# Normalising two batches ahead, first maxima in two halves, and one buffer shared across stages

## The diff under test

Four edits.

1. The squares, norm and normalised rows of batch 1 are made before the projections of batch 0, and those of batch b+2 at the end of batch b (they were those of batch b+1, in the middle of batch b). The loops over batches are written out.
2. The loads of the first three head groups of softmax attention are issued one by one between the projections' stores. Before, all three came together, ahead of the last batch's stores.
3. The maxima of the very first head group are negated, transposed, copied and sent in two halves (rows 0 to 511, then 512 to 1023), the first half before the last four units of that group.
4. `qf` is allocated for the whole program. The projections' `part` and `xnT`, the output stage's inputs and the experts' row buffers are now views of it. The output stage's first inputs are loaded during softmax's last batch.

```diff
 # projections, sync
-            store(K)
-            store(KR)
             if not last:
                 load_x(b + 2, B)
+            store(K)
+            store(KR)
...
-        with sp.Fori(0, B - 2) as b:
+        for b in range(B - 2):
             batch(b, False)
...
+        early(sp, 0)
         batch(B - 2, True)
-        early(sp)
+        early(sp, 1)
         batch(B - 1, True)
+        early(sp, 2)
 # gpsimd
-                if j == 0 and not last:
-                    ahead.norm(pool, b + 1)
+                if j == 3 and b + 2 < B:
+                    ahead.norm(pool, b + 2)
...
+        ahead.norm(pool, 1)
         early(pool)
 # scalar
         transposed(0)
+        ahead.squares(act, 1)
...
-            if not last:
-                act.wait_ge(rms_step, b * 3 + 3)
-                ahead.squares(act, b + 1)
...
             if not last:
                 transposed(b + 1)
+            if b + 2 < B:
+                ahead.squares(act, b + 2)
 # vector
         dve.wait_ge(st_done, B * DMA)
+        ahead.normalise(dve, 1)
...
-            if not last:
-                ahead.normalise(dve, b + 1)
             split(b, Q, ring[NOPEQ % 3][:], dve_rel)
...
             middle(b, QR)
+            if b + 2 < B:
+                ahead.normalise(dve, b + 2)
 # softmax attention
-    def load_first(sp):
-        sp.wait_ge(const_ready, 8)
-        for i in range(NG):
-            sp.dma_start(ks[i][QK_ROWS:ROWS], ...)
-        for g in range(3):
-            load(sp, 0, g)
+    def load_first(sp, g):
+        load(sp, 0, g)
+        if g == 1:
+            sp.wait_ge(const_ready, 10)
+            for i in range(NG):
+                sp.dma_start(ks[i][QK_ROWS:ROWS], ...)
...
         for g in range(NG):
             group(B - 1, g, True)
+            if g == 1:
+                sp.wait_ge(y_out[0], NG * DMA + 1)
+                inputs.load(sp)
 # gpsimd
-        negate(0, 0, 0)
+        pool.wait_ge(max_used, FIRST_UNITS + 2)
+        parts(0, slice(0, MCOLS), slice(0, ST // 2), ...)
+        pool.wait_ge(mx_ready, 1)
+        parts(0, slice(MCOLS, GH * ST), slice(ST // 2, ST), ...)
 # scalar
+        act.wait_ge(mt_ready, 1)
+        nc.scalar.copy(mt[1][:], psM[0:QK_ROWS, 0, 0:P]).then_inc(mt_copied, 1)
+        act.wait_ge(mt_copied, 1)
+        send_first(0, mt[1], m_half_in)
         copy_maxima(0, -1)
-        act.wait_ge(mt_copied, 1)
-        for part in range(3):
-            act.dma_start(qs[0][QK_ROWS + part:...], mt[0][part * 32:(part + 1) * 32, :]).then_inc(m_in, DMA)
+        act.wait_ge(mt_copied, 2)
+        send_first(1, mt[0], m_in)
 # tensor
         for u in range(UN):
+            if u == FIRST_UNITS + 4:
+                pe.wait_ge(neg_step, 5)
+                pe.wait_ge(max_used, FIRST_UNITS + 5)
+                pe.matmul(psM[0:QK_ROWS, 0, 0:P], nb[0][:]..., ident[:], start=True, stop=True).then_inc(mt_ready, 1)
             unit(0, 0, u)
...
-                if k == 0:
-                    pe.wait_ge(m_in, at(b, g, 3 * DMA, 3 * DMA))
+                if first and g == 0 and k == 0:
+                    pe.wait_ge(m_half_in, GH * DMA)
+                if k == (4 if first and g == 0 else 0):
+                    pe.wait_ge(m_in, at(b, g, 3 * DMA, GH * DMA))
 # output stage's inputs, issued from softmax's last batch
+    def load(sp):
+        sp.dma_start(yT, y_dram.rearrange("b h g p t -> (b h) p g t")[0]).then_inc(y_in, DMA)
+        sp.dma_start(wo, ...)   # and wr, ln2, rb
+        for j, w in enumerate((Wg_s, Wu_s, Wd_s)):
+            sp.dma_start(w_raw[:, 0, j], ...).then_inc(raw_in[0], DMA)
```

More of the change, by code:

```diff
@@ L36, with linear_attention @@
 DMA = 16
-def linear_attention(nc, x, Wq, bq, Wk, bk, Wv, bv, Wo, bo, x1, kf, res, st_done, ahead):
+def linear_attention(nc, x, Wq, bq, Wk, bk, Wv, bv, Wo, bo, x1, kf, res, st_done, ahead, qf):
     XW = D + 1
@@ L644, in latent_inputs, with latent_projections @@
                  sync, gpsimd, squares, norm, weights, normalise)
-def latent_projections(nc, x1, qp, kp, v_dram, ctx, ring_ctx, spare, res, st_done, ahead):
+def latent_projections(nc, x1, qp, kp, v_dram, ctx, ring_ctx, spare, res, st_done, ahead, flat):
     K, KR, Q, QR = range(4)
@@ L670, in latent_projections @@
     t1, t2 = (spare[:, 2, 2 * i:2 * i + 2].rearrange("p h t -> p (h t)") for i in range(2))
-    part = sb("part", [P, 4, 3, S], BF16)
+    part = flat[:, 0:6 * S].bitcast(BF16).rearrange("p (j i s) -> p j i s", i=3, s=S)
     vs = sb("vs", [P, NG, ST, GH, VW])
@@ L699, in store @@
                     sp.dma_start(dst[b, i, rows, :], part[:, j, i, :]).then_inc(part_out[j], DMA)
+            if not last:
+                load_x(b + 2, B)
             store(K)
             store(KR)
-            if not last:
-                load_x(b + 2, B)
             sp.wait_ge(act_rel, b * 5 + 5)
@@ L723, in gpsimd @@
     def gpsimd(pool, early):
-        pool.memset(vs[:], 0.0).then_inc(vs_ready, 1)
-        pool.wait_ge(vs_ready, 1)
-        pool.memset(vs[:, :, :, :, MHD], 1.0).then_inc(vs_ready, 1)
+        pool.memset(vs[:], 0.0).then_inc(const_ready, 1)
+        pool.wait_ge(const_ready, 8)
+        pool.memset(vs[:, :, :, :, MHD], 1.0).then_inc(const_ready, 1)
         def batch(b, last):
             for j in range(4):
-                if j == 0 and not last:
-                    ahead.norm(pool, b + 1)
+                if j == 3 and b + 2 < B:
+                    ahead.norm(pool, b + 2)
                 pool.wait_ge(m_ready, b * 4 + (j + 1))
                 pool.tensor_tensor(part[:, j, 2, :], r1[:, j, :], part[:, j, 1, :], ALU.subtract).then_inc(l_ready, 1)
+        ahead.norm(pool, 1)
         early(pool)
-        with pool.Fori(0, B - 1) as b:
+        for b in range(B - 1):
             batch(b, False)
@@ L772, in batch @@
                 transposed(b + 1)
+            if b + 2 < B:
+                ahead.squares(act, b + 2)
             act.wait_ge(rot_ready, b * 2 + 2)
             high(b, QR, rot[:, 1, :])
-        with act.Fori(0, B - 1) as b:
+        for b in range(B - 1):
             batch(b, False)
@@ L822, in batch @@
             middle(b, QR)
-        with dve.Fori(0, B - 1) as b:
+            if b + 2 < B:
+                ahead.normalise(dve, b + 2)
+        for b in range(B - 1):
             batch(b, False)
@@ L877, in batch @@
                 transposes(b + 1, False)
-        with pe.Fori(0, B - 1) as b:
+        for b in range(B - 1):
             batch(b, False)
         batch(B - 1, True)
-    return Latent(sync, gpsimd, scalar, vector, tensor, act_rel, dve_rel, l_ready)
+    return Latent(sync, gpsimd, scalar, vector, tensor, act_rel, dve_rel, l_ready, turn)
 def rope_table():
@@ L914, in softmax_attention @@
     LOAD = 7 * DMA
+    FIRST_UNITS = sum(1 for i, jj, part in Y_UNITS if i < ST // 2)
+    MCOLS = GH * ST // 2
     def at(b, g, per, n):
@@ L1045, in prepare @@
         pool.memset(ones[:], 1.0).then_inc(const_ready, 1)
+        for i in range(2):
+            pool.memset(nb[i][:], 0.0).then_inc(const_ready, 1)
     def gpsimd(pool):
@@ L1057, in negate @@
[L1057 to L1062, removed]
-        negate(0, 0, 0)
+            out = [nb[par][:, c].rearrange("p (j i) -> p j i", j=GH) for c in range(3)]
@@ new lines, in negate, with parts, by_head @@
+            parts(par, slice(0, GH * ST), slice(0, ST), out, neg_step, done)
+        def parts(par, cols, tiles, out, step, done):
+            def by_head(t):
+                return t[:, cols].rearrange("p (j i) -> p j i", j=GH)
+            minus, rest, none = by_head(neg[par]), by_head(rem[par]), by_head(zero)
+            pool.tensor_tensor(minus, none, mx[par][:, 0, tiles].rearrange("p i j -> p j i"), ALU.subtract).then_inc(step, 1)
+            pool.wait_ge(step, done(1))
+            pool.tensor_tensor(out[HI], minus, none, ALU.add).then_inc(step, 1)
+            pool.wait_ge(step, done(2))
+            pool.tensor_tensor(rest, minus, out[HI], ALU.subtract).then_inc(step, 1)
+            pool.wait_ge(step, done(3))
+            pool.tensor_tensor(out[MID], rest, none, ALU.add).then_inc(step, 1)
+            pool.wait_ge(step, done(4))
+            pool.tensor_tensor(out[LO], rest, out[MID], ALU.subtract).then_inc(step, 1)
@@ L1066, in group @@
+        first_parts = nb[0][:].rearrange("p c n -> p (c n)").rearrange("p (x j c i) -> p x c j i", x=2, j=GH, c=3)
+        pool.wait_ge(max_used, FIRST_UNITS + 2)
+        parts(0, slice(0, MCOLS), slice(0, ST // 2), [first_parts[:, 0, c] for c in range(3)], neg_step, lambda n: n)
+        pool.wait_ge(mx_ready, 1)
+        parts(0, slice(MCOLS, GH * ST), slice(ST // 2, ST), [first_parts[:, 1, c] for c in range(3)], neg_step, lambda n: 5 + n)
         def group(b, g, last):
@@ L1125, in copy_y, with send_first @@
             nc.scalar.copy(yb[qh][:], psO[:]).then_inc(y_copied, 1)
+        def send_first(half, src, landed):
+            tiles = slice(half * HALF, half * HALF + HALF)
+            for j in range(GH):
```

(125 more changed lines are left out.)

68 lines of the change are left out of this document (24 added, 44 removed).

## What the kernel has to compute

```python
def mla(xn, ...):                       # xn = rmsnorm(x1, w_ln1)
    kv_lat, q_lat = xn @ W_kvd, xn @ W_qd
    k, q, v = kv_lat @ W_ku, q_lat @ W_qu, kv_lat @ W_vu
    q_rope, k_rope = rope(q_lat @ W_ropeq), rope(xn @ W_ropek)
    kk, qq = concat([k, k_rope]), concat([q, q_rope])   # 16 heads of 16
    scores = where(causal, qq @ kk.T * scale, -max)     # 1024 x 1024 per head
    return (softmax(scores) @ v) @ W_o
x = x1 + mla(...)
x = layernorm(x + moe(rmsnorm(x, w_ln2)))               # 1 shared + 7 routed experts, top 2
```

## Where the time went without the edit

| | |
|---|---|
| profiled execution, its own time | 1677.47 us |
| span of its trace | 1675.7 us |
| busy: PE / DVE / ACT / POOL | 1484.9 / 1018.9 / 755.4 / 323.5 us |
| mean granted TensorE clock, of full speed | 0.934 |

### Profiler output for the unedited kernel

One profiled execution on the slowest core, in us unless ns is written; L12 is line 12 of the kernel. 1 busy time (PEld: TensorE's weight loads), 2 busy tenths in 40 slices (PEclk: granted clock), 3 DMA queues, 4 the chain that ended last, 5 costly groups with the idle time before them and its releaser, 6 DMA issues. The chain is left out here.

```text
span 1675.7 us, 25951 instructions
## 1 busy us (share of the span) xinstructions
PE 1484.9 (89%) x8924; PEld 999.3 (60%) x8924; DVE 1018.9 (61%) x1829; ACT 755.4 (45%) x1771; POOL 323.5 (19%) x399
## 2 busy tenths in 40 slices
PE   6899999999998686589999999986967889999993
PEld 5677777787786443234444444432336767888882
DVE  6637528428334579667777777664415756658776
ACT  3512412422321243047777777754744433555543
POOL 3100100100010334000000000000006567305236
PEclk9999999999998888589999999997989879999997
DMA  4000100100101275542423424381035514435434
GB/s 141 26 26 1 50 25 0 50 25 0 51 13 49 78 260 183 154 138 72 110 76 88 99 69 105 86 274 43 21 132 170 167 50 138 158 105 173 137 100 128
DMA packets 101542, 157.95 MB, mean 94 GB/s; under 512 B 14348, under 2 KB 76172, under 8 KB 97852
## 3 DMA queue, kind: packets, MB, share of 16 engines
q1 hardware_dynamic: 95148, 139.75, 27.7%
q0 software_dynamic: 6144, 16.79, 3.2%
q10 hardware_dynamic: 144, 0.02, 0.0%
HBM read 89.97 MB, written 66.06 MB: 93 GB/s over the span
## 5 line engine op out<-in xcount | busy, mean ns | idle before, releaser
L1086 DVE TENSOR_REDUCE sm_mx<-sm_psMax 128x2 f32<-128x1024 f32 (+3 forms) x384 | 354.1, 954 | 161.6 <-PE sm_psMax L1180 82.7
L1143 ACT ACTIVATE pt<-sm_psS 128x512 f32<-128x512 f32 (+3 forms) x768 | 340.3, 494 | 163.8 <-PE sm_psS L1237 127.5
L1234 PE MATMUL sm_psS<-sm_qs,sm_ks 99*128 99x512 bf16 (+3 forms) x768 | 229.1, 331 | 29.8 <-DMA sm_qs<-sm_mt 26.7
L1177 PE MATMUL sm_psMax<-sm_ks,sm_qs 96*128 96x512 bf16 (+3 forms) x768 | 215.9, 344 | 27.6 <-DMA sm_vp<-v_rows 21.8
L1234 PEld LDWEIGHTS sm_psS<-sm_qs,sm_ks 99*128 99x128 bf16 x768 | 72.5, 97 | 192.8 <-ACT pt L1143 122.1
L1218 PE MATMUL sm_psO<-pt,sm_vp 128*32 128x512 f32 (+3 forms) x1536 | 163.7, 499 | 0.4 <-ACT sm_yb L1125 0.4
L1177 PEld LDWEIGHTS sm_psMax<-sm_ks,sm_qs 96*128 96x128 bf16 x768 | 73.1, 101 | 84.0 <-issue 27.4
L527 PE MATMUL psX<-kx,qf 128*128 128x256 f32 x512 | 116.5, 390 | 0.0
L475 PE MATMUL psX<-xs,kf 128*128 128x257 f32 x512 | 115.9, 380 | 0.0
L527 PEld LDWEIGHTS psX<-kx,qf 128*128 128x128 f32 x512 | 100.3, 196 | 15.2
L1237 PE MATMUL sm_psS<-sm_mask_t,sm_ident 128*128 128x128 bf16 x512 | 108.0, 221 | 0.0
(11 more groups left out here) (263 smaller groups left out, 2842.7 us busy)
## 6 DMA issues: line engine op xcount, KB each, us to landing
x_slots<-sm_clear SPq DMA_DIRECT2D x2, 4864.0 KB, 21.6
ex_xg<-x_slots SPq DMA_DIRECT2D x76, 128.0 KB, 2.1
y_slots<-ex_y_rows SPq DMA_DIRECT2D x76, 128.0 KB
v_rows<-lp_vs SPq DMA_DIRECT2D x4, 2048.0 KB, 10.6
sm_vp<-v_rows SPq DMA_DIRECT2D x16, 512.0 KB
y_cols<-sm_yb SPq DMA_DIRECT2D x32, 256.0 KB, 3.7
rt_yT<-y_cols SPq DMA_DIRECT2D x8, 1024.0 KB, 6.0
k_parts<-lp_part SPq DMA_DIRECT2D x24, 256.0 KB, 2.4
```

Source lines behind the costliest of these rows:

```text
L1086: dve.tensor_reduce(mx[par][:, part, i, 2 * jj:2 * jj + 2], psA[u % 2][:, :, 0:w], AX.X, ALU.max).then_inc(max_used, 1)
L1143: nc.scalar.activation(pt[:, k % 3, j, 0:n], psB[(k * GH + j) % 3][:, 0:n], ACT.Exp).then_inc(e_ready, 1)
L1177: last = pe.matmul(psA[u % 2][:, a, 0:w], q[0:QK_ROWS, j, i * P:(i + 1) * P], kk[0:QK_ROWS, j, part * HALF:part * HALF + w], start=True, s ...
L1234: done = pe.matmul(psB[(k * GH + j) % 3][:, 0:n], ks[g][:, j, i * P:(i + 1) * P], qs[g][:, j, q0:q0 + n], start=True, stop=not diagonal)
```

## Expected

The prediction took VectorE as nearly full in the projections (23.3 us busy in a batch of 27) and as pacing the first maxima. Its gains, 4 + 11 + 5 + 4.5 + 3 = 27.5 us, gave 1649 us, range 1638 to 1661.

## On the chip

Change in run time: -1.5%.

The changed kernel takes 1650.55 us, the median of 4 runs (1648.62 to 1652.74), against 1675.49 us for the kernel before in the same rounds: ratio 0.9851, 95% interval 0.9834 to 0.9868. That is 24.9 us or 1.5% less, in the forecast range (1638 to 1661) and 1.5 us from the forecast 1649.

A forecast was written before the change was run, and what follows sets the result against it.

The forecast's parts named there:

- The projections: Projections: VectorE nearly full, so its waits go while normalising only moves; the projections end 4 us earlier.
- the first rotation: Start of the projections: it comes after batch 1 is loaded, squared and normalised, costing 5 us, 3.95 of it normalising.
- three waits of 2.15 us and 3 us for the third batch: Projections: VectorE's wait for the next batch's product goes three times; perhaps 3 us more, the third batch normalising nothing.
- The gap before the maxima: Between projections and first maxima: first head group already in SBUF, so VectorE's idle 11.00 us is gained.
- The clock: First maxima: if TensorE's clock, 0.50 there, comes back sooner, up to 2 us more.
- The wait for the maxima's DMA: Before the first scores: 5.61 us wait falls away, as the first four steps need only the first half; counted 5.
- The start of the output stage: Only yT's load goes from 8.62 us, about 4.5; the 2.93 us wait for VectorE goes too, say 3.
- The way to lose: Projections: first group's early 2 MB delays third-batch stores, part buffers free late, 30 us go, 1679 to 1682; slower: 0.03.
- its four steps: Projections 4 us, gap before the maxima 11, maxima's DMA wait 5, start of the output stage 4.5 + 3.

## Looking back

### Why the prediction was right

The main cause of the outcome is the new place of the loads for the first head groups: the first group's is issued before the projections' third batch of stores, and no longer behind them with the other two groups' loads directly after it. VectorE stood idle for 11.00 us between its last split and its first reduction, and now goes from one to the other. Put into the kernel before by itself, this edit takes 11.5 us off (1665.96 against 1677.46); taken out of the changed kernel, it costs 12.2 us (1662.76 against 1650.55). TensorE's own wait there had been 21.78 us, and only the part of it during which VectorE was idle too could be gained. TensorE still waits 7.76 us, for VectorE.

These are the loads in SyncE's timeline, in the kernel before (first four rows) and in the changed kernel (last two):

```profile
658.17 1.94 SPq L985 DMA_DIRECT2D sm_qs<-q_parts  x3
661.54 0.42 SPq L987 DMA_DIRECT2D sm_vp<-v_rows  x1
662.00 3.85 SPq L985 DMA_DIRECT2D sm_qs<-q_parts  x3
665.90 8.04 SPq L985 DMA_DIRECT2D sm_ks<-k_parts  x3
...
625.47 1.95 SPq L989 DMA_DIRECT2D sm_qs<-q_parts  x3
628.85 0.42 SPq L991 DMA_DIRECT2D sm_vp<-v_rows  x1
```

Before, the second group's loads began at 662.00, while the first group's were under way. From 658.17 until TensorE was released at 685.33 the DMA engines moved data at 132 GB/s, some 3.6 MB, which is more than the first group's 2 MB. An estimate from these rows: at that rate the first group alone would take 16 us and land at about 674, just ahead of VectorE's last split. So issuing the other two groups later might have closed much of the gap without the early place. Both runs above changed the two things together, and which of them is needed stays open.

Point by point:

- *The projections, 4 us forecast.* Right. From their first transposes to VectorE's last split they took 115.0 us before and 111.2 after, and 115.2 us with the normalising put back alone. TensorE's three waits of 4.9 us came back in that run, and the stage grew by 4.0 us, not by 14.6: VectorE sets its length. The parts: the first rotation came 4.9 us later counted from the first transposes (11.9 us before, 16.8 after; 5 forecast). From one first rotation of a batch to the next it took VectorE 28.4, 26.6 and 26.8 us before and 25.4, 25.5 and 21.2 after, and the last batch 21.3 and 22.2: 8.8 us less, against the 9.45 that the forecast had from three waits of 2.15 us and 3 us for the third batch. The waits had been 3.90, 2.15 and 2.27 us, 1.9 us more than was read; VectorE's new waits for ScalarE in the second and the fourth batch, 0.73 and 1.71 us, took that back. So the parts agree only roughly, and that they come to 4 us is in part luck. In total time only 1.8 us of the 4.0 could be seen, less than the intervals resolve.
- *The gap before the maxima, 11 us forecast.* Right, as above.
- *The clock, up to 2 us forecast beside the sum.* It didn't happen. TensorE's granted clock was 0.50, its lower level of 1.2 GHz, from 669 to 703 us, after a stretch of 8 us in which it was busy for 0.24, as it had been 0.50 before after 22 us nearly idle. Windows of the changed kernel (us, busy us of PE, PEld, DVE, ACT and POOL with instructions, granted clock, DMA share, GB/s):

```profile
661.00:669.00 8.00, 0.24 (x3) 0.20 (x3) 6.71 (x7) 1.04 (x1) 2.12 (x1) 0.71 0.67 200
669.00:703.00 34.00, 28.95 (x115) 11.46 (x114) 27.73 (x34) 0.52 (x2) 4.33 (x11) 0.50 0.75 234
703.00:720.00 17.00, 15.99 (x119) 7.37 (x118) 15.14 (x17) 10.05 (x23) 0.00 (x0) 0.93 0.19 68
```

  The stage's length is VectorE's, and from the first reduction to the first scores it fell only by the transfer's wait: 38.25 us before, 33.16 after. The page "TensorE: Matmul & The Clock Gate" of the Trainium skill (Part 1) has in its table the array at 1.2 or at 2.4 GHz, and gives 426.7 ns from start to start for 512 columns at the lower one. The trace agrees: 702.62 to 703.04, the score product before its mask, is 0.42 us.
- *The wait for the maxima's DMA, 5 us forecast.* Right: 5.61 us before, none after, and 4.92 us again, with 5.2 us more in the time, with the maxima sent in one piece. The same three transfers kept TensorE for 5.61, 4.92 and 3.39 us in the kernel before, in the changed kernel with one piece and with the early loads alone; the DMA engines were 0.98, 0.87 and 0.50 busy in the 5.6 us in which the transfers were issued. So the length of the wait goes with what else the engines hold. The transfers are issued by ScalarE and the loads by SyncE; the page "DMA: Bandwidth & Descriptors" of the Trainium skill (Issuing engines are not separate DMA queues) says that both run on the same 16 engines and interleave. No run here moved the transfers to another issuer, so these traces only fit that.
- *The start of the output stage, 4.5 + 3 us forecast.* Right at the place itself: TensorE's wait there fell from 8.62 to 4.07 us, and the stage still doesn't begin before the last y's store has landed, as the forecast had it: in both traces 3.2 us pass between the end of softmax's last products and the stage's first instruction. With the second wait of 2.93 us gone too, the lead grew from 22.12 to 30.25 us between softmax's last products and the first product with W_o, 8.1 us; with the loads put back, the waits of 8.86 and 2.49 us returned. In the time only 5.8 us came back.
- *The way to lose, stores held up by the early load.* It exists, but cost little. The third batch's store of v took 16.3 us to land, against 7.1 before. In the fourth batch ScalarE waited 3.11 us for the store of v and 3.55 us for one of k, and VectorE then 1.71 us for ScalarE. That batch took VectorE 22.2 us (647.12 to 669.35) against 21.3 before (653.62 to 674.95): 0.9 us, not the 15 that were feared. With the loads put back together the projections took 110.3 us instead of 111.2 (558.04 to 668.36), and VectorE's wait of 1.71 us was absent; in three other variants that keep the early load it was 1.54 to 1.95 us. So it is the early load that costs this. With the early loads alone on the kernel before, that store took 16.8 us, and no engine waited for it: the buffers had the time to spare that the forecast gave as its reason for doubt.

With one part of the change undone at a time (the early loads, the normalising, the maxima in halves, the output stage's early load) the kernel lost 12.2 + 1.8 + 5.2 + 5.8 = 25.0 us, against a measured gain of 24.9 us. Each of these differences is uncertain by some 4 us, going by the intervals (by the ratios to the kernel before they are 11.2, 2.0, 4.0 and 7.0 us), so the sum shows only that the parts don't hide one another on a large scale; that it meets the gain to 0.1 us is luck.

The forecast of 27.5 us was 2.6 over. In the two traces its four steps came to 28.0 us. It left out 1.7 us gained before the projections, 2.1 us gained in the experts, and 5.6 us lost in the output stage, so that the total is near partly because these cancel in part. (The two profiled executions differ by 26.5 us, the medians by 24.9.) From the first product with W_o to the experts' first product that stage took 114.1 us in the trace before and 119.7 in the one after, and VectorE waited 5.67 us for rows of x1 in it. But the change isn't shown to be at fault: with the early softmax loads alone, where the output stage is that of the kernel before, it took 117.6 us; in the other variants it took 114.5, 114.5, 116.1, 117.0 and 117.2. One profile of each kernel can't tell the change's share of the 5.6 us from this spread.

Late rows of x1 don't explain it by themselves. The kernel before waited for them too, 2.97 and 4.91 us, more in all than the changed kernel, and with the normalising put back alone the stage had 9.3 us of such waits and took 114.5 us. Asking for x1 a block earlier took the waits away and gave 1648.56 us, 2.0 less than the changed kernel, within the uncertainty, and a stage of 116.1 us. What does go with the stage's length in all eight traces is TensorE's granted clock: 0.84 where it took 114.1 to 114.5 us, 0.83 at 116.1 and 117.2, 0.82 at 117.0 and 117.6, and 0.81 at 119.7. Whether a lower clock makes the stage longer or waits in a longer stage lower the clock stays open.

### What to carry to other kernels

Find the engine that sets a stage's length and count its idle time, not the longest wait on the page. TensorE's 21.78 and three times 4.95 us were worth 11 and 4, because VectorE was working during most of them. Where two stages meet, a load whose data have been ready for two batches need not stand in the queue behind stores that are made later, nor have other groups' loads directly behind it; spread out between the stores, the loads brought 11.5 us alone and cost the projections 0.9 us. The first round of a repeating scheme, here the maxima of the very first group, has nothing to hide behind, so that is where cutting it in halves can pay; no run here tried it in a later round.

### What was not expected

- The linear attention ahead of the change, in which only the place of one buffer was altered, seems about 2 us shorter: its end, TensorE's first transposes behind it, lies at 559.91 and 560.34 us in the two traces with the old allocation, and at 557.56 to 559.12 in the six with the new one. No run isolated it, so it may be chance or the buffer's place.
- The same code of the output stage took 114.1 and 117.6 us in two kernels that differ only 500 us earlier. Here a difference of 3 us in that stage between two single profiles is no evidence about a change.
